# One unsplit row store, inverse sums loaded ahead, and a feed-forward that splits its own rows

## The edit

- Norm: centring multiplies and adds straight from PSUM, without a copy of the mean; the inverse root is written to PSUM, and scaling reads it there.
- Mixing: the normed rows are stored once, unsplit; the inverse sums of a whole chunk have a buffer of eight tiles and are loaded at the start of the chunk before; the split of the next chunk's attention rows (`cut`) stands ahead of the addition of a chunk's last tile. The store of the second batch's inverse sums is waited for only at the chunk that needs them.
- Feed-forward: loads the rows as they are, into four buffers that also take the result and the norm; ScalarE (`upper`) and VectorE (`lower`) split them. Two heads lie in the two halves of the partitions, and each up product is three fp32r matmuls of 64 rows a head, the two heads in turn in the two row halves of the array. The identities are gone: VectorE adds the down product to the rows.

```diff
     def dve_centre(self, dve, n, z):
...
         dve.wait_ge(self.summed, n * 2 + 3)
-        dve.tensor_scalar(self.mean[:, :], self.psum[:, 0, :], 1.0 / D, None, ALU.mult).then_inc(self.centred, 1)
-        dve.wait_ge(self.centred, n * (NPIECE + 1) + 1)
         for i in range(NPIECE):
-            dve.tensor_tensor(self.piece(z, i), self.piece(z, i), self.mean[:, :].unsqueeze(1).to_broadcast([P, PIECE, CH]),
-                              ALU.subtract).then_inc(self.centred, 1)
+            dve.scalar_tensor_tensor(out=self.piece(z, i), in0=self.psum[:, 0, :].unsqueeze(1).to_broadcast([P, PIECE, CH]),
+                                     scalar=-1.0 / D, in1=self.piece(z, i), op0=ALU.mult, op1=ALU.add).then_inc(self.centred, 1)
...
     def dve_invert(self, dve, n):
...
-        dve.reciprocal(self.root[:, :], self.root[:, :]).then_inc(self.scaled, 1)
+        dve.reciprocal(self.psum[:, 1, :], self.root[:, :]).then_inc(self.scaled, 1)
         dve.wait_ge(self.scaled, n * (NPIECE + 1) + 2)
...
     def dve_scale(self, dve, z, i):
-        dve.tensor_tensor(self.piece(z, i), self.piece(z, i), self.root[:, :].unsqueeze(1).to_broadcast([P, PIECE, CH]),
+        dve.tensor_tensor(self.piece(z, i), self.psum[:, 1, :].unsqueeze(1).to_broadcast([P, PIECE, CH]), self.piece(z, i),
                           ALU.mult).then_inc(self.scaled, 1)
...
-def mix(nc, x_chunks, att_o, att_l, att_inv, w_hi, w_lo, bias_o, perm, x1_hi, x1_lo):
+def mix(nc, x_chunks, att_o, att_l, att_inv, w_hi, w_lo, bias_o, perm, x1):
...
-        inv = sb("inv", [P, IR, CH], F32)
+        inv = sb("inv", [P, KT, CH], F32)
...
-        x_hi = sb("x1_high", [P, KT, CH], F32R)
...
             def load_inv(c):
+                sp.wait_ge(divided, c * KT)
                 for k in range(KT):
-                    sp.wait_ge(divided, (c - 1) * KT + k + 1)
-                    sp.dma_start(inv[:, k % IR, :], inv_source(c, k)).then_inc(inv_loaded[k % IR], DMA)
+                    sp.dma_start(inv[:, k, :], inv_source(c, k)).then_inc(inv_loaded, DMA)
...
             def store(c, slot):
-                for done, x1, src, stored in ((x_hi_done, x1_hi, x_hi[:, :, :].bitcast(F32), hi_stored),
-                                              (x_lo_done, x1_lo, z[:, slot, :, :], lo_stored)):
-                    if stored is lo_stored:
-                        sp.wait_ge(lo_stored, (c + 2) * NPIECE * DMA)
-                    for i in range(NPIECE):
-                        sp.wait_ge(done, c * NPIECE + i + 1)
-                        sp.dma_start(x1[ds(c, 1), i * PIECE * P:(i + 1) * PIECE * P, :].rearrange("c (k p) t -> p (c k) t", p=P),
-                                     norm.piece(src, i)).then_inc(stored, DMA)
+                for i in range(NPIECE):
+                    sp.wait_ge(norm.scaled, norm.scaled_at(c, i))
+                    sp.dma_start(x1[ds(c, 1), i * PIECE * P:(i + 1) * PIECE * P, :].rearrange("c (k p) t -> p (c k) t", p=P),
+                                 norm.piece(z[:, slot, :, :], i)).then_inc(stored, DMA)
...
+                sp.dma_start(inv[:, k, :], inv_source(0, k)).then_inc(first_in[k], DMA)
...
-            sp.sem_inc(hi_stored, NPIECE * DMA)
-            sp.sem_inc(lo_stored, 2 * NPIECE * DMA)
-            sp.wait_ge(inverted, 1)
-            sp.dma_start(att_inv[1].rearrange("h (q t) -> (h q) t", t=CH), sums).then_inc(inverses_out, DMA)
-            sp.wait_ge(inverses_out, DMA)
+            sp.sem_inc(stored, 2 * NPIECE * DMA)
...
             def chunk(c, slot, past, more):
                 if more:
                     sp.wait_ge(a_split, (c + 1) * KT)
                     load_att(c + 1)
+                    if c + 1 == CPB:
+                        sp.wait_ge(inverses_out, DMA)
                     load_inv(c + 1)
+                if c == 0:
+                    sp.wait_ge(inverted, 1)
+                    sp.dma_start(att_inv[1].rearrange("h (q t) -> (h q) t", t=CH), sums).then_inc(inverses_out, DMA)
                 if past:
                     store(c - 1, (slot - 1) % ZS)
...
-            def split(n, z_of):
-                for i in range(NPIECE):
-                    if i == 0:
-                        act.wait_ge(hi_stored, (n + 1) * NPIECE * DMA)
-                    act.wait_ge(norm.scaled, norm.scaled_at(n, i))
-                    act.activation(norm.piece(x_hi, i), norm.piece(z_of, i), ACT.Copy).then_inc(x_hi_done, 1)
...
-                    split(c - 1, behind)
...
             def divide(c, tiles):
                 for k in tiles:
-                    if k == 0:
+                    if c == 0:
+                        dve.wait_ge(first_in[k], 2 * DMA)
+                    elif k == 0:
                         dve.wait_ge(att_loaded, c * DMA)
-                    dve.wait_ge(inv_loaded[k % IR], ((c - 1) * (KT // IR) + k // IR + 1) * DMA)
-                    dve.tensor_tensor(att[:, k, :], att[:, k, :], inv[:, k % IR, :], ALU.mult).then_inc(divided, 1)
+                        dve.wait_ge(inv_loaded, c * KT * DMA)
+                    dve.tensor_tensor(att[:, k, :], att[:, k, :], inv[:, k, :], ALU.mult).then_inc(divided, 1)
...
-            def split(n, z_of, pieces):
-                for i in pieces:
-                    dve.wait_ge(x_hi_done, n * NPIECE + i + 1)
-                    dve.tensor_tensor(norm.piece(z_of, i), norm.piece(z_of, i), norm.piece(x_hi, i).bitcast(F32),
-                                      ALU.subtract).then_inc(x_lo_done, 1)
-            for k in range(KT):
-                dve.wait_ge(first_in[k], 2 * DMA)
-                dve.tensor_tensor(att[:, k, :], att[:, k, :], norm.squares[:, k, :], ALU.mult).then_inc(first_divided, 1)
-            def chunk(c, slot, past, more):
-                behind = z[:, (slot - 1) % ZS, :, :]
+            divide(0, range(KT))
+            def cut(c):
...
                 for k in range(KT):
                     dve.wait_ge(a_hi_done, c * KT + k + 1)
                     dve.tensor_tensor(a_lo[:, k, :], att[:, k, :], a_hi[:, k, :].bitcast(F32), ALU.subtract).then_inc(a_split, 1)
-                if past:
-                    add_tile(c - 1, KT - 1, behind)
-                else:
+            def chunk(c, slot, past, more):
+                behind = z[:, (slot - 1) % ZS, :, :]
+                if not past:
+                    cut(c)
                     dve.wait_ge(sums_in, DMA)
                     dve.reciprocal(sums, sums).then_inc(inverted, 1)
                     dve.wait_ge(bias_in, KT * DMA)
...
                     add_tile(c, m, z[:, slot, :, :])
                     if past and m == 0:
                         norm.dve_centre(dve, c - 1, behind)
-                    if more and 2 <= m < 6:
-                        divide(c + 1, (2 * m - 4, 2 * m - 3))
+                    if more and 1 <= m < 5:
+                        divide(c + 1, (2 * m - 2, 2 * m - 1))
                     if past and m == 3:
                         scale(c - 1, behind)
-                    if past and m >= 5:
-                        split(c - 1, behind, (0, 1) if m == 5 else (2, 3))
+                if more:
+                    cut(c + 1)
+                    add_tile(c, KT - 1, z[:, slot, :, :])
...
-def feed(nc, x1_hi, x1_lo, perm, up, down, eye_pair, out):
+def feed(nc, x1, perm, up, down, out):
...
+        XS = 4
+        x = sb("x4", [P, XS, KT, CH], F32)
+        t_hi = sb("t_hi", [P, 2, KT, CH], F32R)
+        t_lo = sb("t_lo", [P, 2, KT, CH], F32R)
+        up_hi = sb("up_hi", [P, KT, FM], F32R)
+        up_lo = sb("up_lo", [P, KT, FM], F32R)
...
+        act_out = sb("act_out", [P, 2, MT, 2, CH], F32)
...
-        ps_u = ctx.enter_context(nc.psum_tensor("ps_u", [P, 2, MT, CH], F32))
+        ps_u = ctx.enter_context(nc.psum_tensor("ps_u", [P, MT, 2, CH], F32))
...
+            def load(c):
+                if c >= XS:
+                    sp.wait_ge(scattered, c - XS + 1)
+                for i in range(NPIECE):
+                    sp.dma_start(norm.piece(x[:, c % XS, :, :], i),
+                                 x1[c, i * PIECE * P:(i + 1) * PIECE * P, :].rearrange("(k p) t -> p k t", p=P)).then_inc(x_loaded[c % XS], DMA)
+            sp.dma_start(up_in[:, :, :], up).then_inc(up_loaded, DMA)
+            load(0)
+            sp.dma_start(w_dn[:, :, :, :], down).then_inc(down_in, DMA)
...
+            for c in range(1, NCH):
+                load(c)
...
         @block.scalar
         def _(act):
...
+            act.wait_ge(up_loaded, DMA)
+            act.activation(up_hi[:, :, :], up_in[:, :, :], ACT.Copy).then_inc(up_hi_done, 1)
+            def upper(c, pieces):
+                for i in pieces:
+                    act.wait_ge(x_loaded[c % XS], (c // XS * NPIECE + NPIECE) * DMA)
+                    act.activation(norm.piece(t_hi[:, c % 2, :, :], i), norm.piece(x[:, c % XS, :, :], i), ACT.Copy).then_inc(t_hi_done, 1)
+            def gelu(c, i, m):
+                act.wait_ge(up_ready, (c * KT + i) * MT + m + 1)
+                if c * KT + i >= 2:
```

(271 more changed lines are left out.)

26 lines of the change are left out of this document (3 added, 23 removed).

## The program it belongs to

```python
x = L0_attn_x
x = _layernorm(x + _L0_attn_ref(x, w_qkv, b_qkv, w_o, b_o), axis=-1)
x = _layernorm(x + _L0_ffn_ref(x, up, down, perm), axis=-1)
...
    # in _L0_ffn_ref
    t = t[:, perm].reshape(b * l, h, d)
    t = jnp.einsum('bhd,hdm->bhm', t, up)
    t = jax.nn.gelu(t, approximate=False)
    t = jnp.einsum('bhm,hmd->bhd', t, down)
    t = t.reshape(b * l, h * d)[:, unperm]
```

## Where the time went without the edit

| | before |
|---|---|
| median of 3 runs | 3702.03 us (3693.47 to 3707.68) |
| the profiled execution, its span | 3699.78 us, 3698.1 us |
| busy PE / PEld | 3419.3 us (92%) / 1951.9 us (53%) |
| busy DVE / ACT / POOL | 2152.0 us (58%) / 1672.9 us (45%) / 2164.3 us (59%) |
| moved by DMA | 305.08 MB, HBM read 186.47 MB, written 114.29 MB |

### Profiler output for the unedited kernel

The page is one execution under the profiler, slowest core; times in us unless marked ns, Lnnn a source line. Parts: engine busy times, 40 slices in busy tenths (PEclk is TensorE's granted clock), DMA queues, the critical chain, the costliest instruction groups (busy, mean ns, idle before and its releaser), DMA issues. The chain is left out here.

```text
span 3698.1 us, 50345 instructions
## 1 busy us (share of the span) xinstructions
PE 3419.3 (92%) x18396; PEld 1951.9 (53%) x18396; DVE 2152.0 (58%) x4460; ACT 1672.9 (45%) x3091; POOL 2164.3 (59%) x1523
## 2 busy tenths in 40 slices
PE   6999997999999999999999999999995888868995
PEld 5888884444444444444444444444443676644442
DVE  3232226676676666666767666667641666663544
ACT  2111111665565555556556556566562222225553
POOL 2444441666666666666666666666664554623776
PEclk9999996999999999999999999999997998989998
DMA  4444434111111011011011021021003455538752
GB/s 153 140 124 123 140 92 132 36 47 39 32 47 47 25 47 47 25 47 50 27 47 47 24 56 47 16 59 47 21 14 105 155 174 196 172 118 179 172 154 77
DMA packets 182758, 305.08 MB, mean 82 GB/s; under 512 B 47088, under 2 KB 55664, under 8 KB 180848
## 3 DMA queue, kind: packets, MB, share of 16 engines
q1 hardware_dynamic: 170864, 264.11, 24.6%
q0 software_dynamic: 11648, 37.76, 3.1%
HBM read 186.47 MB, written 114.29 MB: 81 GB/s over the span
## 5 line engine op out<-in xcount | busy, mean ns | idle before, releaser
L559 ACT ACTIVATE probs<-ps_s 128x512 f32<-128x512 f32 (+3 forms) x2560 | 1218.7, 537 | 878.1 <-PE ps_s L707 857.3
L618 POOL TENSOR_TENSOR pairs<-probs 128x1024 f32<-128x1024 f32 (+2 forms) x640 | 1228.8, 1940 | 507.9 <-ACT probs L559 507.9
L645 DVE TENSOR_REDUCE part_max<-ps_m 128x1 f32<-128x512 f32 x1536 | 984.6, 685 | 356.0 <-PE ps_m L697 353.0
L707 PE MATMUL ps_s<-q_st,k_st 98*128 98x512 f32 (+3 forms) x2560 | 1023.0, 412 | 4.4 <-ACT probs L559 2.9
L697 PE MATMUL ps_m<-k_st,q_st 96*128 96x512 f32 (+3 forms) x2560 | 906.1, 384 | 27.5 <-DMA ident<-identity 22.5
L707 PEld LDWEIGHTS ps_s<-q_st,k_st 98*128 98x128 f32 x2560 | 484.2, 190 | 785.9 <-ACT probs L559 639.6
L641 DVE CUSTOM_DVE_ANT_0 scratch<-ps_m,causal 128x128 f32<-128x128 f32 (+3 forms) x1024 | 469.6, 488 | 283.0 <-PE ps_m L697 277.8
L718 PE MATMUL ps_o<-probs,v_st 128*32 128x512 f32 (+3 forms) x5120 | 609.3, 548 | 1.0 <-POOL probs L602 0.9
L697 PEld LDWEIGHTS ps_m<-k_st,q_st 96*128 96x128 f32 x2560 | 497.6, 195 | 119.3 <-DMA ident<-identity 22.7
L729 PE MATMUL ps_l<-pairs,ones 128*32 128x512 f32 (+1 forms) x2560 | 316.3, 566 | 0.9 <-POOL pairs L618 0.9
L1134 PE MATMUL ps<-a_hi,wo_hi 128*128 128x512 f32 x512 | 214.5, 419 | 94.5 <-DVE a_lo L1096 92.7
(11 more groups left out here) (91 smaller groups left out, 3428.2 us busy)
## 6 DMA issues: line engine op xcount, KB each, us to landing
qk_halves<-halves SPq DMA_DIRECT2D x160, 256.0 KB
q_st<-qk_halves SPq DMA_DIRECT2D x64, 512.0 KB, 4.9
x_in<-x_chunks SPq DMA_DIRECT2D x8, 2048.0 KB, 11.6
q_st<-qk_halves SPq DMA_DIRECT2D x64, 256.0 KB, 3.5
att_o<-o_sb SPq DMA_DIRECT2D x64, 256.0 KB, 2.6
x_hi<-x_high SPq DMA_DIRECT2D x32, 512.0 KB, 4.9
x_lo<-z SPq DMA_DIRECT2D x32, 512.0 KB, 4.0
t_st<-x_hi SPq DMA_DIRECT2D x32, 512.0 KB, 11.5
```

The costliest lines, as they stand in the source:

```text
L559: act.activation(probs[:, x % RING, j, off:CH], ps_s[:, n % SB, off:CH], ACT.Exp, scale=HD ** -0.5).then_inc(exp_done, 1)
L618: pool.tensor_tensor(pairs[:, x // 2 % 2, heads, off:CH], probs[:, (x - 1) % RING, heads, off:CH], probs[:, x % RING, heads, off:CH], ALU. ...
L645: dve.tensor_reduce(part_max[:, j, t, g:g + 1], ps_m[:, bank, 0:w], AX.X, ALU.max).then_inc(m_used, 1)
L707: pe.matmul(ps_s[:, n % SB, off:CH], k_st[0:ROWS + 2, p % 2, kt * P:(kt + 1) * P], q_st[0:ROWS + 2, c, j, off:CH], start=True, stop=True). ...
```

## Forecast, written ahead of the run

Mixing was taken as bound by TensorE's waits for split tiles, feed-forward by its chain through GpSimd. Gains of 70 us in mixing and 10 us for the rest sum to 80 us, so 3622 us, range 3590 to 3660.

## On the chip

Run time went up by 1.3%.

The changed kernel takes 3745.05 us (median of 4 runs, 3741.77 to 3756.03) against 3697.75 us of the kernel before in the same session: 1.0133 times, 95% interval 1.0097 to 1.017. It is slower, by 1.3%. The profiled execution has a span of 3740.1 us.

The account below looks back on a forecast made before the run.

Parts of the forecast that it names:

- 5 were to be gained: Feed-forward: first two chunks some 7 us each faster, against 9 us in all added at 1.5 us a chunk.
- mixing gains 70 us: Mixing stage: most of 57 us of TensorE waits go, plus about 15 us from a better clock.
- TensorE's 57 us of waits for the split tiles: Mixing: TensorE waits 92.7 us for `a_lo` in eight waits, 57 us without the first of 35.4 us.
- the clock then holds: Mixing: granted clock, 0.90 on average, no longer falls after a stall; about 15 us gained.
- loads asked for a chunk ahead are there in time: Mixing: inverses load a chunk ahead; VectorE had waited 68.2 us for the broadcast inverse sums.
- feed-forward's chain through GpSimd: Feed-forward: 39.8 us from mean to mean, of which 25.9 us of tallies and scatters stay.
- 1.5 us a chunk more: Feed-forward: added for centring behind another tile's addition and idle TensorE's possible lower clock; 9 us in all.
- the first two chunks gain 7 us each: Feed-forward chunks without a scatter: unit matmuls fall from 2.05 us to about 1.4, identity matmuls go.
- the new place of the centring: Feed-forward: centring stands behind another tile's addition; part of the 1.5 us a chunk added.
- 5 us between the stages: Between mixing and feed-forward: the missing last split saves about 5 us.
- a slower end: VectorE's eight-tile wait keeps mixing unchanged; serial row halves add some 5 us a feed-forward chunk: about 3740 us; slower 0.03.

## Looking back

### Why the prediction was wrong

The main cause of the slower time: the change put two waits for loads into engines that work in order, where they hold up work that does not need the load. In mixing VectorE waits for all eight inverse tiles at its first division: with a semaphore for each tile, and nothing else changed, the changed kernel falls from 3745 to 3643 us. In feed-forward the four row buffers are reloaded only after a mark that GpSimd sets behind its next tallies, and ScalarE, with the gelus behind it, waits for the reload: with the reload waiting for the scatters themselves it falls from 3745 to 3720 us. With both edits it takes 3617 us, 0.978 times the kernel before. That is near the forecast of 3622 us, but in part by luck: with both edits mixing gained 85 us where 70 were forecast, and feed-forward lost 10 where 5 were to be gained.

- Forecast: mixing gains 70 us, since most of TensorE's 57 us of waits for the split tiles go and the clock then holds. Measured: mixing lost 21 us (449.0 to 470.1). The step that failed is that loads asked for a chunk ahead are there in time. The change asks at the start of the chunk before, but the eight broadcast loads, behind the 2 MB of the attention rows, need 35 us (first issue at 3015.05, division at 3050.22), and VectorE wants all of them 12 us after the first issue. The profile of before had a sign of it: there 33 divisions waited for a tile, up to 6.3 us, and the eight loads were issued over 38 us a chunk, though each was asked for only after a division had freed one of two buffers. The prediction took these waits as a matter of when the loads are asked for; they are as much a matter of the loads' rate: with a semaphore for each tile VectorE still waited 44.9 us for them, in 30 waits of up to 4.8 us, but no longer held up TensorE.
- That mixing could be bound by TensorE alone was right, and more than I had claimed: with a semaphore for each tile a chunk takes 45.3 us at a granted clock of 1.00 (before: 57.9 us, 0.91), a gain of 84 us in the stage.
- Forecast: feed-forward's chain through GpSimd stays and costs 1.5 us a chunk more, 41.3 us. Measured: four chunks took 51 to 53 us. The step that failed is that the chain was taken as it stood; the new buffers closed a second chain, from scatter to mark to reload (7.3 us) to split to gelu to TensorE, and it is longer. With the loads of the last four chunks left out, these chunks took 42 to 43 us, again by the chain through GpSimd: that chain was judged rightly but 1 to 2 us too short. A cost that the forecast had left out covers this: GpSimd's five tallies of a chunk took 10.1 us there, beside VectorE's new splits, and 7.8 us in the kernel before.
- Forecast: the first two chunks gain 7 us each, as the row halves run together. They do: twelve up matmuls take 1.6 us where eight took 2.05. But the gain was 4 and 3 us. 2.6 us of the difference is the new place of the centring, which I had counted in the later chunks alone: the first mean is summed at 3382.33, and centring starts at 3384.94, behind a down product and its addition. The rest was not isolated.
- Forecast: 5 us between the stages for the split that is no longer made. Measured: 4.9 us; no run isolated the cause.
- I named a slower end: VectorE waiting for all eight tiles, and the row halves running one after the other, 3740 us. The first half came true; the second did not, and the reload, which I had not seen, took its place; that 3740 lies near the 3745 measured is luck. A 3% chance for it was far too little, as the first half stood plainly in the diff.

### What to carry to other kernels

A load issued earlier is in time only if its own duration, at its own rate and behind what is queued ahead of it, is shorter than the lead; take that from the times at which its users got it before. When several small waits are folded into one, the one stands at the first use and lasts until the last arrival, and in an in-order engine everything behind it waits too. When buffers serve load, result and store in turn, follow the buffer once round: what frees it, whether that signal stands behind other work of its engine, and who waits for the refill.

### What the runs showed of the hardware

The broadcast loads of the inverses are slow of themselves. The DMA of the changed kernel from 3015 to 3052 us, in 40 slices of 0.93 us (busy share in tenths, GB/s):

```profile
DMA  0589999822222222232222266878788878522000
GB/s 0 86 281 401 405 412 394 301 95 95 102 102 102 102 100 104 100 120 102 102 102 102 100 164 224 224 188 277 257 250 248 261 257 235 217 104 91 16 0 0
```

The attention rows move at about 400 GB/s; the inverse tiles, until the gathers join them, at about 100 GB/s on 0.2 of the 16 engines. The Trainium skill, "DMA: Bandwidth & Descriptors", section "Rules for kernel authors", says that a transfer whose slowest dimension has fewer than 16 entries uses at most that many engines. The source here is ordered as 4 heads, 32 copies, 512 elements, so four of sixteen would work; the trace agrees (0.2 in the slices, 0.26 for this queue alone between 3024 and 3037 us). Another order of the load was not tried.

GpSimd's tally of 512 columns takes 1.28 us, and 2.07 us while VectorE makes the low parts, which in turn take 2.0 us instead of 1.2. The Trainium skill, "SBUF — State Buffer", section "Who interferes with whom", has a VectorE instruction with two SBUF inputs contend with a GpSimd one that reads SBUF. The trace agrees. Neither waits out the whole of the other: a pair takes 2.07 us, less than the 2.5 us that one after the other would.
